# Softmax row sums as three bfloat16 parts, and one low-part split moved from VectorE to GpSimd

### What does this kernel compute?

```python
q, k, v = hidden @ Wq, hidden @ Wk, hidden @ Wv      # 2 batches, 16 heads, 4 groups, 1024 tokens, head size 128
q, k = rope(q), rope(k)
scores = (einsum('bhtd,bhsd->bhts', q, k) + alibi) / sqrt(128)
scores = where(causal, 30 * tanh(scores / 30), -inf)
probs = softmax(scores)                              # exp(...) over its row sum
x = x + einsum('bhts,bhsd->bhtd', probs, v) @ Wo + bo
x = x + ffn(layernorm(x))                            # top-1 of 32 experts
```

### Which lines change?

The column of ones becomes bfloat16, and a fp32 sum of 512 queries is taken apart into three parts: its upper 16 bits read in place as bfloat16 (`leading`), the upper 16 bits of what is left (`psums_1`), and the last rest in bfloat16 (`psums_2`). Both subtractions are on VectorE (`split_sums`, `split_rest`), for each half of the queries. TensorE's sum becomes two jobs per head, each with 4 x 3 bfloat16 matmuls in place of 4 fp32 ones, at other places of `steps`. `psums` has one buffer instead of two. The low part of unit 1's probabilities (128x512) is subtracted on GpSimd. The first 128 columns of `psums` are written by an affine_select instead of a multiplication.

```diff
@@ -93,13 +93,13 @@
 
 
     if h == HEADS:
-        return ([("pv", u - LAG) for u in range(LAG)] + [("sum", 0)] + [("out", t) for t in range(NT)])
+        return ([("sum", 0)] + [("pv", u - LAG) for u in range(LAG)] + [("sum", 1)] + [("out", t) for t in range(NT)])
     more = h < HEADS - 1
     q = [[("q", n)] if more else [] for n in range(2)]
     k = [[("k", n)] if more and h % REP == REP - 1 else [] for n in range(2)]
     v = [("v", j) for j in range(NT // 2)] if h and h % (2 * REP) == 0 else []
     o = [[("out", t)] if h else [] for t in range(NT)]
-    total = [("sum", 0)] if h else []
+    total = [[("sum", half)] if h else [] for half in range(2)]
     s = [[("qk", u)] for u in range(NU)]
     c = [[("pv", u - LAG)] if h or u >= LAG else [] for u in range(NU)]
     x = [EXTRA.get((h, i), []) for i in range(9)]
@@ -109,8 +109,8 @@
         early, late = [q[0], []], [[], q[1]]
     else:
         early, late = q, [[], []]
-    return (x[0] + s[0] + early[0] + c[0] + x[1] + s[1] + early[1] + c[1] + v + x[2] + s[2] + total + o[0] + late[0]
-            + k[0] + x[3] + c[2] + o[1] + x[4] + s[3] + late[1] + o[2] + x[5] + k[1] + c[3] + o[3] + x[6] + s[4] + o[4]
+    return (x[0] + s[0] + total[0] + early[0] + c[0] + x[1] + s[1] + early[1] + c[1] + v + x[2] + s[2] + o[0] + late[0]
+            + k[0] + x[3] + c[2] + total[1] + o[1] + x[4] + s[3] + late[1] + o[2] + x[5] + k[1] + c[3] + o[3] + x[6] + s[4] + o[4]
             + o[5] + x[7] + c[4] + o[6] + o[7] + x[8])
 
 
...
@@ -269,7 +275,11 @@
         probs = sb("probs", [P, P_SLOTS, 1024])
         p_hi = sb("p_hi", [P, S_SLOTS, 1024], F32R)
         p_lo = sb("p_lo", [P, S_SLOTS, 1024], F32R)
-        psums = sb("psums", [P, 2, T])
+
+
+        psums = sb("psums", [P, T])
+        psums_1 = sb("psums_1", [P, 512])
+        psums_2 = sb("psums_2", [P, 512], BF16)
         probs_end = place[0]
         ctx_hi = sb("ctx_hi", [P, T], F32R)
         ctx_lo = sb("ctx_lo", [P, T], F32R)
...
@@ -321,6 +331,11 @@
         score_ps = ctx.enter_context(nc.psum_tensor("score_ps", [P, 2, 1024], F32))
         ctx_ps = ctx.enter_context(nc.psum_tensor("ctx_ps", [P, 2, 512], F32))
         work = ctx.enter_context(nc.psum_tensor("work", [P, 2, 512], F32))
+
+        def leading(ap):
+
+            return ap.bitcast(BF16).rearrange("p (n a) -> p n a", a=2)[:, :, 1]
+
 
         weight_ps = score_ps[:, :, :].rearrange("p a n -> p (a n)")
         match_ps, total_ps = ctx_ps[:, 1, 0:2 * E], ctx_ps[:, 0, 0:E]
...
@@ -538,7 +555,10 @@
                 s, g = c % S_SLOTS, h // REP % 2
                 if h % (2 * REP) == 0 and u == 0:
                     pe.wait_ge(bank_read, EMPTIED[JOB[(h or -1, "v", NT // 2 - 1)]])
-                pe.wait_ge(p_split_lo, c + 1)
+                if u == 1:
+                    pe.wait_ge(p_split_lo_pool, h + 1)
+                else:
+                    pe.wait_ge(p_split_lo, h * (NU - 1) + u + (u < 1))
                 if u < 2 and h:
                     pe.wait_ge(ctx_split_lo, 2 * (h - 1) + u + 1)
                 for kt, qc, q0, w_, col in UNITS[u]:
@@ -547,11 +567,15 @@
                                    kt == (6 if qc else 0), kt == (7 if qc else 2), skip=True)
                 last.then_inc(pv_done, 1)
 
-            def sum_probs(i, h):
-                pe.wait_ge(p_added, (h + 1) * ADDS)
+            def sum_probs(i, h, half):
+                pe.wait_ge(psums_left_2, 2 * h + half + 1)
                 dst = bank(i)
-                for t in range(NT):
-                    last = mm(dst[:, t:t + 1], psums[:, h % 2, t * P:(t + 1) * P], ones[:, :], start=True, stop=True)
+                for t in range(4):
+                    q = slice(t * P, (t + 1) * P)
+                    all_q = slice((4 * half + t) * P, (4 * half + t + 1) * P)
+                    mm(dst[:, t:t + 1], leading(psums[:, all_q]), ones_b[:, :], start=True, stop=False)
+                    mm(dst[:, t:t + 1], leading(psums_1[:, q]), ones_b[:, :], start=False, stop=False)
+                    last = mm(dst[:, t:t + 1], psums_2[:, q], ones_b[:, :], start=False, stop=True)
                 last.then_inc(bank_filled, 1)
 
             def project_out(i, h, t):
...
@@ -1018,16 +1043,31 @@
                 return v.tensor_tensor(xt_lo[:, :, t * P:(t + 1) * P], src.rearrange("p (c n) -> p c n", c=DC),
                                        xt_hi[:, :, t * P:(t + 1) * P].bitcast(F32), ALU.subtract)
 
-            def invert(h):
-                i = JOB[(h, "sum", 0)]
+            def split_sums(h, half):
+                dve.wait_ge(p_added, h * ADDS + (11 if half else 4))
+                if h or half:
+                    dve.wait_ge(bank_filled, (sum_job(h, 0) if half else sum_job(h - 1, 1)) + 1)
+                own = psums[:, half * 512:half * 512 + 512]
+                v.tensor_tensor(psums_1[:, :], own, leading(own), ALU.subtract).then_inc(psums_left_1, 1)
+
+
+            def split_rest(h, half):
+                dve.wait_ge(psums_left_1, 2 * h + half + 1)
+                v.tensor_tensor(psums_2[:, :], psums_1[:, :], leading(psums_1[:, :]), ALU.subtract
+                                ).then_inc(psums_left_2, 1)
+
+            def invert(h, half):
+                i = sum_job(h, half)
                 dve.wait_ge(bank_filled, i + 1)
-                v.reciprocal(rinv[:, :], work[:, i % 2, 0:NT]).then_inc(bank_read, 1)
+                if h:
+                    dve.wait_ge(bank_read, EMPTIED[JOB[(h, "out", 4 * half + 3)]])
+                v.reciprocal(rinv[:, 4 * half:4 * half + 4], work[:, i % 2, 0:4]).then_inc(bank_read, 1)
 
             def add_out(h, t):
                 i = JOB[(h, "out", t)]
                 dve.wait_ge(bank_filled, i + 1)
-                if t == 0:
-                    dve.wait_ge(bank_read, EMPTIED[JOB[(h, "sum", 0)]])
+                if t % 4 == 0:
+                    dve.wait_ge(bank_read, EMPTIED[sum_job(h - 1, t // 4)])
                 if (h - 1) % H:
                     dve.wait_ge(bank_read, EMPTIED[JOB[(h - 1, "out", t)]])
                 elif t == 0:
@@ -1110,14 +1150,22 @@
                         split(unsplit)
                         unsplit = None
                     if kind == "qk":
+                        if n == 2 and h:
+                            split_rest(h - 1, 1)
+                        elif n == 3:
+                            split_sums(h, 0)
+                        elif n == 4:
+                            split_rest(h, 0)
                         bias(c)
-                        unsplit = c - 1 if c else None
+                        if n == 1 and h:
+                            split_sums(h - 1, 1)
+                        unsplit = c - 1 if c and n != 2 else None
                     elif kind in ("q", "k"):
                         rotate((h, kind, n))
                     elif kind == "v":
                         split_v(h, n)
                     elif kind == "sum":
-                        invert(h)
+                        invert(h - 1, n)
                     elif kind == "out":
                         add_out(h, n)
                     elif kind == "ln":
...
@@ -1348,7 +1398,7 @@
                 pool.wait_ge(masked, h * MASKS + MASK_RANK[u])
 
             def add_probs(h, k, q0, q1, a, b_=None):
-                sums = psums[:, h % 2, q0:q1]
+                sums = psums[:, q0:q1]
                 if h * ADDS + k > 1:
                     pool.wait_ge(p_added, h * ADDS + k - 1)
                 if b_ is None:
@@ -1356,17 +1406,23 @@
                 else:
                     p.tensor_tensor(sums, a, b_, ALU.add).then_inc(p_added, 1)
 
+            def split(c):
+                s, w_ = c % S_SLOTS, WIDTH[c % NU]
+                pool.wait_ge(p_split_hi, c + 1)
+                p.tensor_tensor(p_lo[:, s, 0:w_], probs[:, c % P_SLOTS, 0:w_], p_hi[:, s, 0:w_].bitcast(F32),
+                                ALU.subtract).then_inc(p_split_lo_pool, 1)
+
             def sum_unit(h, u):
                 def pr(unit, c0, c1):
                     return probs[:, (h * NU + unit) % P_SLOTS, c0:c1]
 
+                if u in (0, 2) and h:
+                    pool.wait_ge(bank_filled, sum_job(h - 1, u // 2) + 1)
                 if u == 0:
-                    if h > 1:
-                        pool.wait_ge(bank_filled, JOB[(h - 1, "sum", 0)] + 1)
                     add_probs(h, 1, P, 512, pr(0, P, 512), pr(0, 512, 896))
                     pool.wait_ge(p_added, h * ADDS + 1)
-                    p.tensor_tensor(psums[:, h % 2, 0:P], pr(0, 0, P), ones[:, :].to_broadcast([P, P]), ALU.mult
-                                    ).then_inc(p_added, 1)
+                    p.affine_select(out=psums[:, 0:P], in_=pr(0, 0, P), compare_op=ALU.is_ge, fill=0.0, base=0,
+                                    pattern=[[1, P]], channel_multiplier=-1).then_inc(p_added, 1)
                     add_probs(h, 3, 384, 512, pr(0, 896, 1024))
                 elif u == 1:
```

(22 more changed lines are left out.)

### Where does the old version spend its time?

The page is one execution under the profiler, slowest core; times in us unless marked ns, Lnnn a source line. Parts: engine busy times, 40 slices in busy tenths (PEclk is TensorE's granted clock), DMA queues, the critical chain, the costliest instruction groups (busy, mean ns, idle before and its releaser), DMA issues. The chain is left out here.

```text
span 1193.8 us, 15854 instructions
## 1 busy us (share of the span) xinstructions
PE 1116.9 (94%) x5551; PEld 890.3 (75%) x5551; DVE 938.6 (79%) x1250; ACT 646.9 (54%) x833; POOL 832.1 (70%) x839
## 2 busy tenths in 40 slices
PE   4989999999999998889999999999999988779996
PEld 4878888888888887788888888888887777344443
DVE  7778888885888997758888888688887777877773
ACT  3476566664666666545666666556676655311110
POOL 3697888785878885587888888667976555135552
PEclk9999999999999998999999999999999999889998
DMA  5020000001000000000200000100000207758871
GB/s 194 19 90 26 27 18 19 18 27 37 18 18 27 19 19 18 18 27 19 96 28 18 26 19 27 27 19 18 27 19 18 80 9 296 316 205 307 305 275 38
DMA packets 31150, 84.63 MB, mean 71 GB/s; under 512 B 6871, under 2 KB 7383, under 8 KB 26848
## 3 DMA queue, kind: packets, MB, share of 16 engines
q1 hardware_dynamic: 22416, 66.23, 16.5%
q0 software_dynamic: 7168, 12.60, 3.1%
q10 hardware_dynamic: 1488, 4.78, 1.0%
HBM read 79.40 MB, written 16.78 MB: 81 GB/s over the span
## 5 line engine op out<-in xcount | busy, mean ns | idle before, releaser
L1355 POOL TENSOR_TENSOR psums<-psums,probs 128x512 f32<-128x512 f32 (+3 forms) x256 | 265.7, 1038 | 74.7 <-ACT probs L761 60.3
L758 ACT ACTIVATE probs<-probs 128x1024 f32<-128x1024 f32 (+1 forms) x160 | 155.9, 975 | 177.8 <-DVE probs L990 177.3
L996 DVE TENSOR_TENSOR p_lo<-probs,p_hi 128x1024 fp32r<-128x1024 f32 (+1 forms) x160 | 194.9, 1218 | 19.7 <-ACT p_hi L771 19.0
L1037 DVE SCALAR_TENSOR_TENSOR acc<-work,rinv,acc 128x512 f32<-128x512 f32 x248 | 179.6, 744 | 31.7 <-PE work L489 31.1
L771 ACT ACTIVATE p_hi<-probs 128x1024 fp32r<-128x1024 f32 (+1 forms) x160 | 155.0, 969 | 68.3 <-POOL probs L1345 48.0
L761 ACT ACTIVATE probs<-probs 128x1024 f32<-128x1024 f32 (+1 forms) x160 | 156.2, 976 | 5.2
L487 PE MATMUL ctx_ps<-p_hi,v_hi 128*128 128x512 f32 (+3 forms) x384 | 131.4, 342 | 7.6 <-DVE p_lo L996 7.3
L487 PE MATMUL work<-xt_hi,w_hi 128*128 128x512 f32 x320 | 129.7, 405 | 6.3 <-DVE xt_lo L1018 4.2
L487 PE MATMUL score_ps<-q_hi,k_hi 128*128 128x512 f32 (+3 forms) x384 | 133.4, 348 | 0.3 <-POOL k_lo L1333 0.3
L488 PE MATMUL score_ps<-q_lo,k_hi 128*128 128x512 f32 (+3 forms) x384 | 133.3, 347 | 0.0
L489 PE MATMUL score_ps<-q_hi,k_lo 128*128 128x512 f32 (+3 forms) x384 | 133.2, 347 | 0.0
(11 more groups left out here) (148 smaller groups left out, 2383.6 us busy)
## 6 DMA issues: line engine op xcount, KB each, us to landing
mask<-masks_dram SPq DMA_DIRECT2D x32, 1024.0 KB, 8.5
w_in<-w_dram SPq DMA_DIRECT2D x45, 256.0 KB, 2.7
wo_in<-wo_dram SPq DMA_DIRECT2D x32, 256.0 KB, 2.7
rows_scratch<-acc SPq DMA_DIRECT2D x2, 2048.0 KB, 8.4
rows_scratch<-late_rows ACTq DMA_DIRECT2D x2, 2048.0 KB, 15.7
acc<-x_dram SPq DMA_DIRECT2D x1, 2048.0 KB, 8.4
acc<-x_dram SPq DMA_DIRECT2D x6, 256.0 KB, 6.0
weight_t<-weight_dram SPq DMA_DIRECT2D x1, 1024.0 KB, 5.2
```

The lines of the kernel that those rows point to most:

```text
L758: f(probs[:, s, 0:w_], probs[:, s, 0:w_], ACT.Tanh, scale=1.0 / (TANH_CAP * DH ** 0.5)).then_inc(tanhed, 1)
L996: v.tensor_tensor(p_lo[:, s, 0:w_], probs[:, c % P_SLOTS, 0:w_], p_hi[:, s, 0:w_].bitcast(F32), ALU.subtract).then_inc(p_split_lo, 1)
L1037: v.scalar_tensor_tensor(out=to, in0=work[:, i % 2, :], scalar=rinv[:, t:t + 1], in1=tile, op0=ALU.mult, op1=ALU.add).then_inc(bank_read, 1)
L1355: p.tensor_tensor(sums, sums, a, ALU.add).then_inc(p_added, 1)
```

### How long did it take before?

| what | value |
|---|---|
| median time of three runs | 1194.59 us |
| the profiled execution | 1195.59 us, span 1193.8 us |
| TensorE, VectorE, ScalarE, GpSimd busy, whole span | 94%, 79%, 54%, 70% |
| from 60 to 500 us: TensorE, VectorE, GpSimd busy | 425.06, 362.83, 347.40 of 440 us |
| from 500 to 990 us: the same | 473.12, 390.85, 371.01 of 490 us |
| from 300 to 330 us: the same | 29.67, 25.75, 23.96 of 30 us |
| GpSimd, the first 128 columns of `psums` times ones (L1368) | 1.47 us once per head |
| GpSimd, an affine_select of 128x128 (L1345) | 0.29 us |
| GpSimd, a 128x512 subtraction into fp32r (L1333) | 1.30 us |
| VectorE, `rinv` (L1024) | 0.20 us once per head |

### What happened to the run time?

The edit cost 6.1% of the run time.

The changed kernel takes 1268.86 us (median of four runs, 1266.47 to 1271.97) against 1195.64 us before: a ratio of 1.0614 with a 95% interval of 1.0582 to 1.0645, so 73 us slower. The profiled execution took 1271.97 us, its span is 1270.2 us. Some 2.3 us are lost per head.

What follows compares the result with a forecast made beforehand. The prediction took TensorE to set the pace, VectorE second. A TensorE saving of 13 to 24 us over 32 heads, less about 10 us given back for VectorE, left about 10 us gain: 1184 us, range 1170 to 1200.

Steps and rivals of the forecast that it cites:

- TensorE sets the pace: Through the heads TensorE was taken as pacer, busy 473.12 of 490 us from 500 to 990 us, VectorE second.
- the sum leaves its path: On TensorE, 24 bfloat16 passes replace the 1.70 us fp32 sum, saving 0.4 to 0.75 us a head, 13 to 24 us.
- The 0.1 us set aside for the start of a second job: On TensorE, splitting the sum into two jobs was to add some 0.1 us of pipeline filling.
- VectorE pays about 2.2 us a head: Four subtractions at about 0.68 us and a 0.20 us second inversion, less the moved split's 0.68 us.
- two subtractions fall where VectorE waits for scores anyway: Two of VectorE's four subtractions a head were to fall into its existing 0.64 us wait for scores.
- one in a full stretch: Subtraction ahead of the fifth unit's bias, where VectorE has 0.17 us idle: costs 0.2 to 0.4 us a head, about 10 us.
- GpSimd is near level: On GpSimd, 1.30 us more for the split was to be nearly offset by 1.47 us turning into about 0.3 us.
- The strongest way to the other side: VectorE, at 25.75 + 2.2 of 30 us in dense heads, becomes pacer; heads wait about 0.9 us, ending near 1204 us.

### Why was the prediction wrong?

The forecast was 1184 us, range 1170 to 1200; measured were 1268.86.

The main cause is VectorE: the four subtractions a head that make the bfloat16 parts. With each replaced by statistics over 8 columns (0.16 us on VectorE, one SBUF input), everything else kept, the kernel took 1206.43 us instead of 1268.86: 62 us, against a net loss of 73. The larger part of it is not their length but that a subtraction with both inputs in SBUF and GpSimd's SBUF work wait for each other: with statistics over 512 columns instead, the same 0.69 us on VectorE but one SBUF input, the kernel took 1229.93 us. So 38.9 us are exclusion and 23.5 us occupation. (The statistics also write six values instead of 512; that this does not matter is argued from the bias, which writes 1024 columns from one SBUF input and one in PSUM and kept its 1.27 us.)

- That TensorE sets the pace and the sum leaves its path, saving 0.4 to 0.75 us a head: the pace was read rightly, and the passes shrank more. They take about 0.64 us a head instead of 1.70. The 0.1 us set aside for the start of a second job is shown by no row; both jobs with their starts are in the 0.64 us. What was not in the sum are the waits that came with it: TensorE's waits from 60 to 1000 us grew from 32 to 98 us.
- That VectorE pays about 2.2 us a head, four subtractions at 0.68 us and an inversion less the moved split: the step that failed. The 0.68 us came from one undisturbed row. The subtractions took 0.93 and 1.19 us on average, and the other two-input subtraction, `p_lo`, grew from 1.31 to 1.53 us. VectorE's busy time grew by 3.9 us a head (938.6 to 1062.4 us, by 32). The sign was there before the change: rows of `p_lo` over 1024 columns ran from 1.21 to 1.36 us in one head, and the longest of that tile took 2.30 us.
- What lengthens them can be read from single rows: a 1.30 us subtraction of GpSimd took 2.27 us while `p_lo` ran, and a 0.68 us one of VectorE took 1.75 behind GpSimd's addition. The Trainium skill, SBUF — State Buffer, section "SBUF: two separate sides", states a rule for it: VectorE, with an instruction of two SBUF inputs, and GpSimd, with one that reads SBUF, contend for a shared port pair; the one that starts first holds it by an exclusive lock for its whole instruction, and the other blocks. By that rule GpSimd pays too. The trace agrees in these rows.
- That two subtractions fall where VectorE waits for scores anyway, and that one in a full stretch costs 0.2 to 0.4 us, together 10 us: this step failed too, as a term far too small. At undisturbed length, one-input instructions in their places cost 23.5 us more than short ones. Nor does another place help: with three of the four put behind the biases the time was 1268.55 us.
- That GpSimd is near level, as 1.47 us would turn into about 0.3: wrong. The 1.47 us are not the length of the multiplication by ones: in 13 of 32 heads it takes 0.40 us, its mean is 1.03, and a row of 1.47 us began 0.01 us behind a `p_lo` on VectorE. So there was little to save. GpSimd was busy 916.2 us instead of 832.1, and still 876.1 with the subtractions shrunk. Taking the moved split back to VectorE made the kernel 7.6 us faster (1261.26 us), though VectorE then had more to do.
- The new order had no price at all in the sum. With the subtractions shrunk, moving the second sum back ahead of the first output tile brought the time from 1206.43 to 1193.36 us. In the new order that tile meets GpSimd's `wo_lo`, which the long sum used to cover, and a later tile meets a bank that VectorE has not yet emptied of a key projection. Most of the gain lies elsewhere: 9.4 of the 14.8 us between the spans of the two profiled executions fell in four heads from 447 to 599 us, where TensorE did the same matmuls at a mean granted clock of 0.93 in the new order and 0.99 with the sum moved back; in the new order it once waits 3.94 us there for the bank of a layer-norm tile, and the clock is 0.50 behind that. What the order costs with the subtractions in place was not measured.
- The strongest way to the other side, VectorE becoming the pacer, comes nearest to what happened: TensorE waits for VectorE. But VectorE is not full, it is busy 422.71 of 490 us; it comes late to the banks. The way was sized at 1204 us, because it too counted undisturbed lengths.

Open: without the subtractions and with the old place of the second sum the kernel is level with before (ratio 0.999), while TensorE's 1.06 us a head would be worth 34 us. Dense heads do gain 0.75 us (25.84 against 26.59 us from one 512-column bias to the same of the next head). In this kernel TensorE still waits 9.9 us in seven heads for the instruction that stands in the place of the second subtraction, and 8.0 us where the profile names nothing it waits for; the rest was not taken apart.

### What carries over to other kernels?

Before work that reads two SBUF tensors goes to VectorE, look at what GpSimd does then: price the instruction by the mean and the longest of its like in the trace, not by an undisturbed one, and add what GpSimd loses. Look at the shortest of a row's like as well before counting on saving it: it may be mostly a wait. Shortening an instruction on the pacing engine also takes away the cover that it gave to others: read which transfers and low parts end under it. In this kernel an engine that was 80 to 86% busy and had to answer in a fixed order had no free 2 us a head.

### What did the runs show of the hardware that was not expected?

- Instructions of VectorE and GpSimd that both read SBUF, VectorE's with two inputs, went one after the other: 0.68 us became 1.75, 1.30 us became 2.27. Statistics over 512 columns, with one input, kept 0.69 us beside GpSimd.
- A bfloat16 pass with one column started 0.027 us after the other (twelve in 0.32 us), an fp32 one 0.106 us (16 in 1.70). Reading every second 16-bit value as the weights cost nothing that can be seen: 0.096 us for such a weight load, 0.095 for one without gaps. An fp32 weight load of the old sum took 0.19 us. The Trainium skill, TensorE: Matmul & The Clock Gate, section "Weight-path perf modes", has a fast weight load for 128 weights that are not fp32; the trace agrees in direction, but no run here separates it from what else differs between the two types.
- Moving the split of 512 columns off a nearly full VectorE made the kernel slower, not faster (1268.86 us with the move, 1261.26 without). The same columns took 1.30 us on GpSimd against 0.68 us; that this is the reason was not shown. Without the two-input subtractions the move made hardly a difference (1206.43 us with it, 1209.58 without).
- Ahead of 466.13 us TensorE stood still for 3.94 us, and the granted clock was 0.50 (1.2 GHz) from 466 to 470 us: the matmuls of 512 columns then started 0.43 us apart instead of 0.23. With another place of one job the longest wait in the same work was 2.56 us, and the clock stayed at 1.00; but a later wait of 2.63 us went with 0.57 from 492 to 496 us.
